# First group's maxima over the first chunk's keys, moved into the projection of a gated cross-attention block

### What is the reference?

```python
H = 16; D = C // H; scale = D ** (-0.5)
qkv = (x @ w_qkv.T).reshape(B, N, 3, H, D).transpose(2, 0, 3, 1, 4)
q, k, v = (qkv[0], qkv[1], qkv[2])
kv = context.reshape(B, N_c, 2, H, D).transpose(2, 0, 3, 1, 4)
k = jnp.concatenate([kv[0], k], axis=2)
v = jnp.concatenate([kv[1], v], axis=2)
attn = jnp.einsum('bhnd,bhmd->bhnm', q * scale, k)
attn = jax.nn.softmax(attn, axis=-1)
out = jnp.einsum('bhnm,bhmd->bhnd', attn, v)
return out.transpose(0, 2, 1, 3).reshape(B, N, C) @ w_proj.T + b_proj
```

### What does the change do?

The 16 maxima of the first group's first 512 queries over its first 512 keys are made during chunks 2 and 3 of the projection, between the units and the values; they use the PSUM banks of the transposes. For that the first group's loads are parted: the queries of the first half and the keys of the context and of the first chunk are loaded once chunk 0 is stored, the rest once the keys and queries that it needs of chunk 1 are stored. The prologue begins at the 17th maximum, and goes over the second chunk's keys alone. The rows of ones of the first key buffer are filled before the last third parts of the projection, those of the second behind the first negation; the wait of GpSimd for the stores now stands behind that negation.

```diff
@@ -1507,6 +1507,8 @@
 
     e.loaded = [sem(f"at_loaded{u}") for u in range(2)]
     e.q2_loaded = [sem(f"at_q2_loaded{u}") for u in range(2)]
+    e.ones_set = sem("at_ones_set")
+    e.first_loaded, e.max_raw, e.max_done = sem("at_first_loaded"), sem("at_max_raw"), sem("at_max_done")
     e.unit_done = unit_done
     U = 4
     CH = NTOK // HB
@@ -1531,6 +1533,10 @@
 
         third_parts(-1, CL)
         for c in range(CH):
+            if c == CH - 1:
+                pool.wait_ge(unit_done, 4 * CH)
+                nc.gpsimd.memset(e.k_aug[0][QROWS:AROWS, :, :], 1.0).then_inc(e.ones_set, 1)
+                pool.wait_ge(e.ones_set, 1)
             third_parts(c, HB)
 
     def sync(sp):
@@ -1543,11 +1549,10 @@
             sp.dma_start(kp[n % DK, :, n // DK, :, 0:CL], e.parts[1][:, n, :, 0:CL]).then_inc(stored[1][n], 16)
         for c in range(CH - 1):
             store_chunk(e, sp, c)
-            if (c + 1) * HB == S:
-                for n in range(4):
-                    sp.wait_ge(stored[0][n], 16 * (c // 2 + 1))
-                    sp.wait_ge(stored[1][n], 16 * (1 + (c + 1) // 2))
-                load_group(e, sp, 0, 0)
+            if c == 0:
+                load_first_half(e, sp)
+            if c == 1:
+                load_second_half(e, sp)
 
     def tensor(pe):
         for n, (src, rows, dst) in enumerate(wturn):
@@ -1569,10 +1574,22 @@
                     last = nc.tensor.transpose(ps[:, XB + i % 2, k * P:(k + 1) * P], e.xn_a[:, u, k * P:(k + 1) * P], e.ident[:])
                 last.then_inc(xT_raw, 1)
 
+        def first_maxima(places):
+            for pos in places:
+                if pos == 0:
+                    pe.wait_ge(xT_ready, NTILE)
+                    pe.wait_ge(e.first_loaded, 16 * 2 * len(QB))
+                if pos >= 2:
+                    pe.wait_ge(e.max_done, pos - 1)
+                t, h = divmod(pos, GH)
+                nc.tensor.matmul(ps[:, XB + pos % 2, :], e.q_aug[0][0:QROWS, 0, h, t * P:(t + 1) * P],
+                                 e.k_aug[0][0:QROWS, h, CL:CL + HB], start=True, stop=True).then_inc(e.max_raw, 1)
+
         turn(0)
         for c in range(CH):
             for u in range(U):
                 i = c * U + u
+                first_maxima(EARLY_VALUES.get((c, u), ()))
                 pe.wait_ge(xT_ready, i + 1)
                 if i >= 2:
                     pe.wait_ge(v_done, i - 1)
@@ -1586,6 +1603,7 @@
                 for k in range(DK):
                     last = nc.tensor.matmul(ps[:, UB + n, :], e.wqkvT[:, k, n * P:(n + 1) * P], e.xT_a[:, c % 2, k, :], start=(k == 0), stop=(k == DK - 1))
                 last.then_inc(unit_raw, 1)
+                first_maxima(EARLY_UNITS.get((c, n), ()))
 
     def scalar(act):
         for n, (src, rows, dst) in enumerate(wturn):
@@ -1673,9 +1691,16 @@
             v.scalar_tensor_tensor(e.left[:, n, 0:w], ps[:, UB + n, 0:w], SCALE[n // DK] if c >= 0 else 1.0, e.parts[c % 2][:, n, 0, 0:w],
                                    ALU.mult, ALU.subtract).then_inc(left1, 1)
 
+        def first_maxima(places):
+            for pos in places:
+                t, h = divmod(pos, GH)
+                dve.wait_ge(e.max_raw, pos + 1)
+                v.tensor_reduce(e.mx[:, 0, h, t, 0:1], ps[:, XB + pos % 2, :], AX.X, ALU.max).then_inc(e.max_done, 1)
+
         def values(c):
             for u in range(U):
                 i = c * U + u
+                first_maxima(EARLY_VALUES.get((c, u), ()))
                 dve.wait_ge(v_raw, i + 1)
                 v.tensor_copy(e.v_all[:, i // TPB, 1 + i % TPB, :], ps[:, VB + i % 2, 0:D]).then_inc(v_done, 1)
 
@@ -1692,13 +1717,16 @@
             if c + 2 < CH:
                 combined(c + 2, (i, i + 1))
             left(c, 0, HB)
+            first_maxima(EARLY_UNITS.get((c, 0), ()))
             if c + 2 < CH:
                 combined(c + 2, (i + 2,))
             left(c, 1, HB)
+            first_maxima(EARLY_UNITS.get((c, 1), ()))
             if c + 2 < CH:
                 combined(c + 2, (i + 3,))
-            left(c, 2, HB)
-            left(c, 3, HB)
+            for n in (2, 3):
+                left(c, n, HB)
+                first_maxima(EARLY_UNITS.get((c, n), ()))
             if c + 2 < CH:
                 shifts(c + 2)
             if c + 1 < CH:
@@ -1725,10 +1753,14 @@
     return g // (NGRP // B), g % (NGRP // B)
 
 
+def group_sources(e):
+
+    return (e.qp.rearrange("c (g h r) t -> c g r h t", h=GH, r=HD), e.kp.rearrange("c (g h r) b t -> c g r h b t", h=GH, r=HD))
+
+
 def load_group(e, sp, g, u):
 
-    qv = e.qp.rearrange("c (g h r) t -> c g r h t", h=GH, r=HD)
-    kv = e.kp.rearrange("c (g h r) b t -> c g r h b t", h=GH, r=HD)
+    qv, kv = group_sources(e)
     b, gg = batch_of(g)
     for n, (cq, ck) in enumerate(zip(QB, KB)):
         rows = slice(n * HD, (n + 1) * HD)
@@ -1738,11 +1770,42 @@
         sp.dma_start(e.q_aug[u][n * HD:(n + 1) * HD, 1, :, :], qv[cq, gg, :, :, bass.ds(b * S + HB, HB)]).then_inc(e.q2_loaded[u], 16)
 
 
+def load_first_half(e, sp):
+
+    qv, kv = group_sources(e)
+    for sem, count in ((e.qkv_stored[1][0], 16), (e.qkv_stored[0][0], 16), (e.qkv_stored[0][DK], 16)):
+        sp.wait_ge(sem, count)
+    for n, (cq, ck) in enumerate(zip(QB, KB)):
+        rows = slice(n * HD, (n + 1) * HD)
+        sp.dma_start(e.q_aug[0][rows, 0, :, :], qv[cq, 0, :, :, 0:HB]).then_inc(e.first_loaded, 16)
+        sp.dma_start(e.k_aug[0][rows, :, 0:CL + HB], kv[ck, 0, :, :, 0, 0:CL + HB]).then_inc(e.first_loaded, 16)
+
+
+def load_second_half(e, sp):
+
+    qv, kv = group_sources(e)
+    for sem in (e.qkv_stored[1][0], e.qkv_stored[1][DK]):
+        sp.wait_ge(sem, 32)
+    for n, ck in enumerate(KB):
+        sp.dma_start(e.k_aug[0][n * HD:(n + 1) * HD, :, CL + HB:KEYS], kv[ck, 0, :, :, 0, CL + HB:KEYS]).then_inc(e.loaded[0], 16)
+    for n, cq in enumerate(QB):
+        sp.dma_start(e.q_aug[0][n * HD:(n + 1) * HD, 1, :, :], qv[cq, 0, :, :, HB:S]).then_inc(e.q2_loaded[0], 16)
+
+
+def loads_of(g, u):
+
+    return (next_of(g, u) + 1) * (2 * 16 * len(QB)) - (16 * len(QB) if u else 0)
+
+
 def load_w2(e, eng, ex):
     w = e.a["L1_ffn_w2"][ex:ex + W2_TURN]
     eng.dma_start(e.w2b[0:IA, ex:ex + W2_TURN, 0, :], w[:, 0:IA].rearrange("e p d -> p e d")).then_inc(e.w2_in, 16)
     eng.dma_start(e.w2b[0:IB, ex:ex + W2_TURN, 1, :], w[:, IA:I1].rearrange("e p d -> p e d")).then_inc(e.w2_in, 16)
 
+
+EARLY = 16
+EARLY_UNITS = {(2, 0): (0,), (2, 1): (1, 2), (2, 2): (3,), (2, 3): (4, 5), (3, 0): (8, 9), (3, 1): (10, 11), (3, 2): (12, 13), (3, 3): (14, 15)}
+EARLY_VALUES = {(3, 1): (6,), (3, 3): (7,)}
 
 STEPS = 2 * MT
 HT = TPB // 2
@@ -1764,8 +1827,9 @@
     nc, ps, sem = e.nc, e.ps, e.sem
     loaded, q2_loaded = e.loaded, e.q2_loaded
     max_in = [sem(f"at_max_in{c}") for c in range(2)]
-    v_ready, ones_set, psum_set = sem("at_v_ready"), sem("at_ones_set"), sem("at_psum_set")
-    max_raw, max_done, misc_raw, misc_done = (sem("at_" + n) for n in ("max_raw", "max_done", "misc_raw", "misc_done"))
+    v_ready, ones_set, psum_set = sem("at_v_ready"), e.ones_set, sem("at_psum_set")
+    max_raw, max_done = e.max_raw, e.max_done
+    misc_raw, misc_done = sem("at_misc_raw"), sem("at_misc_done")
     rows_max, neg_ready, negT_ready = sem("at_rows_max"), sem("at_neg_ready"), sem("at_negT_ready")
     step, carrier = sem("at_step"), sem("at_carrier")
     s_raw, p_ready, pv_done = sem("at_s_raw"), sem("at_p_ready"), sem("at_pv_done")
@@ -1773,6 +1837,8 @@
     half_out, half_inverted, half_done = (sem("at_half_" + n) for n in ("out", "inverted", "done"))
     MAXB, NMAXB, SB, NSB, AB, MB = 0, 3, 3, 3, 6, 7
     PARTS = len(QB)
+    assert EARLY == GH * HT
+    first_order = [(0, 2 * th) for th in range(GH * HT)] + [(0, 2 * th + 1) for th in range(GH * HT)] + [(1, n) for n in range(BEFORE)]
     TURN_FIRST = MAXES + BEFORE // 2 - 1
 
 
@@ -1913,12 +1979,12 @@
             ins.then_inc(half_done, 1)
 
         values(0, 0)
+        pool.wait_ge(v_ready, MT)
+        negate(0, 0)
         projections_stored(pool)
-        pool.wait_ge(v_ready, MT)
-        for u in range(2):
-            g_.memset(e.k_aug[u][QROWS:AROWS, :, :], 1.0).then_inc(ones_set, 1)
-            pool.wait_ge(ones_set, u + 1)
-        negate(0, 0)
+        pool.wait_ge(neg_ready, 1)
+        g_.memset(e.k_aug[1][QROWS:AROWS, :, :], 1.0).then_inc(ones_set, 1)
+        pool.wait_ge(ones_set, 2)
         for i in range(NTILE):
             last = g_.tensor_tensor(e.x[:, i, :], e.x[:, i, :], e.bproj, ALU.add)
         last.then_inc(bias_added, 1)
@@ -1954,6 +2020,8 @@
 
             th, k = divmod(n, 2)
             t, h = divmod(th, GH)
+            if isinstance(g, int) and g == 0 and c == 0 and pos == EARLY:
+                pe.wait_ge(max_done, EARLY)
             if pos >= NMAXB:
                 pe.wait_ge(max_done, before + (pos - NMAXB + 1))
             elif pos == 0 and not (isinstance(before, int) and before == 0):
@@ -2005,9 +2073,9 @@
         odds.at(0)
```

(12 more changed lines are left out.)

### Where does the old version spend its time?

The page is one execution under the profiler, slowest core; times in us unless marked ns, Lnnn a source line. Parts: engine busy times, 40 slices in busy tenths (PEclk is TensorE's granted clock), DMA queues, the critical chain, the costliest instruction groups (busy, mean ns, idle before and its releaser), DMA issues. The chain is left out here.

```text
span 1276.2 us, 23792 instructions
## 1 busy us (share of the span) xinstructions
PE 1121.9 (88%) x6987; PEld 741.3 (58%) x6988; DVE 742.0 (58%) x1996; ACT 604.6 (47%) x1445; POOL 337.4 (26%) x537
## 2 busy tenths in 40 slices
PE   4866999999996889999999999999762799999990
PEld 2756999999995532333333333332351599998980
DVE  6561222222225678888888888883168575554556
ACT  2641122121223524777777777777553433333335
POOL 2002222222211266011110111101000565434745
PEclk9957999999997977999999999999885699999995
DMA  5456667667655273042140430404410599999974
GB/s 151 161 181 221 237 214 232 228 216 242 212 181 152 99 150 53 2 53 34 21 53 2 53 45 9 53 1 106 94 66 25 147 305 295 279 273 264 309 256 143
DMA packets 145438, 185.59 MB, mean 145 GB/s; under 512 B 18182, under 2 KB 119552, under 8 KB 145210
## 3 DMA queue, kind: packets, MB, share of 16 engines
q1 hardware_dynamic: 131658, 151.20, 43.1%
q0 software_dynamic: 11376, 31.08, 8.1%
q10 hardware_dynamic: 2304, 2.10, 0.5%
HBM read 141.29 MB, written 42.83 MB: 144 GB/s over the span
## 5 line engine op out<-in xcount | busy, mean ns | idle before, releaser
L2121 DVE TENSOR_REDUCE arena<-ps 128x1 f32<-128x512 f32 x512 | 327.7, 683 | 57.6 <-PE ps L1961 54.4
L2092 ACT ACTIVATE arena<-ps 128x512 f32<-128x512 f32 (+1 forms) x576 | 301.4, 598 | 125.1 <-PE ps L2002 124.2
L2002 PE MATMUL ps<-arena 99*128 99x512 bf16 (+1 forms) x576 | 215.1, 386 | 3.1 <-ACT arena L2092 2.7
L1961 PE MATMUL ps<-arena 96*128 96x512 bf16 x512 | 203.8, 400 | 4.6 <-DVE arena L2121 3.1
L2002 PEld LDWEIGHTS ps<-arena 99*128 99x128 bf16 (+1 forms) x576 | 56.9, 101 | 172.4 <-ACT arena L2092 138.3
L1991 PE MATMUL ps<-arena 128*17 128x512 f32 (+1 forms) x1152 | 151.6, 598 | 2.1 <-ACT arena L2092 1.0
L1100 PEld LDWEIGHTS ps<-scratch,arena 128*128 128x128 f32 x1248 | 148.2, 195 | 3.6 <-issue 1.7
L1100 PE MATMUL ps<-scratch,arena 128*128 128x128 f32 x1248 | 148.7, 279 | 1.1 <-ACT scratch L1134 1.1
L1305 PE MATMUL ps<-scratch,arena 128*128 128x128 f32 x1140 | 146.0, 279 | 2.6 <-issue 2.5
L1113 PE MATMUL ps<-arena,scratch 128*128 x624 | 141.0, 379 | 0.0
L1305 PEld LDWEIGHTS ps<-scratch,arena 128*128 128x128 f32 x1140 | 137.8, 195 | 3.2 <-issue 3.2
(11 more groups left out here) (336 smaller groups left out, 1318.4 us busy)
## 6 DMA issues: line engine op xcount, KB each, us to landing
arena<-in_L_ffn_W SPq DMA_DIRECT2D x47, 1024.0 KB, 5.5
arena<-in_L_ffn_w SPq DMA_DIRECT2D x190, 192.0 KB
y<-arena SPq DMA_DIRECT2D x38, 320.0 KB
y<-ysb SPq DMA_DIRECT2D x95, 128.0 KB
arena<-k_parts SPq DMA_DIRECT2D x48, 137.6 KB, 5.3
arena<-q_parts SPq DMA_DIRECT2D x96, 64.0 KB, 4.7
arena<-y SPq DMA_DIRECT2D x16, 256.0 KB, 5.9
arena<-in_L_ffn_w SPq DMA_DIRECT2D x8, 512.0 KB, 10.6
```

Source lines behind the costliest of these rows:

```text
L1961: nc.tensor.matmul(ps[:, MAXB + pos % NMAXB, :], e.q_aug[u][0:QROWS, c, h, t * P:(t + 1) * P], e.k_aug[u][0:QROWS, h, CL + k * HB:CL + (k ...
L2002: nc.tensor.matmul(ps[0:rows, SB + n % NSB, :], e.k_aug[u][0:AROWS, h, k0:k0 + rows], e.q_aug[u][0:AROWS, c, h, :], start=True, stop=True) ...
L2092: nc.scalar.activation(e.prob[s % 2][0:rows, h, :], ps[0:rows, SB + (s * GH + h) % NSB, :], ACT.Exp).then_inc(p_ready, 1)
L2121: v.tensor_reduce(e.mx[:, c, h, t, k:k + 1], ps[:, MAXB + pos % NMAXB, :], AX.X, ALU.max).then_inc(max_done, 1)
```

### How long did it take before?

| | us |
|---|---|
| median of three runs (lowest to highest) | 1279.58 (1276.84 to 1282.48) |
| profiled execution, its own time | 1277.89 |
| its span | 1276.2 |
| projection, chunks 2 and 3 | 442 to 461.5 |
| prologue of the attention, to the first score | 461.5 to 490 |
| busy over the span: PE (TensorE) | 1121.9 (88%) |
| busy over the span: DVE (VectorE) | 742.0 (58%) |
| busy over the span: ACT (ScalarE) | 604.6 (47%) |
| busy over the span: POOL (GpSimd) | 337.4 (26%) |

### Did it help?

The kernel needs nearly the same time, 0.41% less.

| | before | after |
|---|---|---|
| median, us (12 runs each) | 1278.43 | 1272.29 |
| lowest to highest, us | 1274.60 to 1282.48 | 1269.49 to 1276.57 |
| ratio, 95% interval | | 0.9959 (0.9945 to 0.9974) |
| profiled execution, its own time, us | 1277.89 | 1270.72 |
| its span, us | 1276.2 | 1269.0 |

The kernel became 6.1 us faster by the medians (their quotient is 0.9952). The ratio over all runs, 0.9959, stands for 5.2 us, and its interval reaches from 3.3 to 7.0 us.

What follows compares the result with a forecast made beforehand. TensorE was taken to bound the projection, VectorE the serial prologue after it. Terms: -9.6 (maxima removed) + 5.4 (projection) + 0.8 (late negation) + 0.5 (loads) = -2.9 us, so 1279.6 becomes about 1276.5 us, range 1271 to 1281.

Steps and rivals of the forecast that it cites:

- a change within 0.5%: Whole kernel: time within 0.5% of before, chance 0.81; faster by over 0.5% had 0.13, slower by over 0.5% 0.06.
- The prologue is serial and VectorE sets it; 16 maxima less take away 9.6 us.: Prologue, first maximum to row maximum: 20.8 us falls to about 11.2 us, 9.6 us less, with 16 of 32 maxima removed.
- The projection gives back 5.4 us, since TensorE has no room there.: Projection's last two chunks: 16 matmuls 3.4 us, last two early maxima 1.2, handover 0.3, delayed value matmuls 0.5; 5.4 us.
- The first half's loads come about 0.5 us late.: Before the first early maximum: loads land 5.3 us after issue, just in time or about 0.5 us late.
- the terms up to there: Up to the first score: 9.6 us removed, 5.4 us given back in the projection, 0.5 us for late loads.
- strongest way to a slower kernel: Projection: first half's loads queue behind stores, land 5 us or more late, TensorE stands; about 1283 us.
- The fill behind the first negation makes the second negation 0.8 us late.: GpSimd: 3.8 us fill moves behind first negation, where it waited 2.99 us; next negation about 0.8 us late, TensorE waits.
- Everything behind follows in series.: After the prologue: the summed change of -2.9 us carries through to the kernel's end, giving about 1276.5 us.

### Why was the prediction right in direction and at half the size?

The measured outcome is 1272.29 us, 6.1 us less than 1278.43 (the ratio of 0.9959 stands for 5.2 us, interval 3.3 to 7.0); forecast were 1276.5 us, 2.9 us less than 1279.58, with a change within 0.5% as the likeliest. That came true narrowly: 0.41% by the ratio, 0.48% by the medians. The main cause is that 16 of the 32 maxima left the serial prologue: the first score comes 4.1 us earlier, counted from the first matmul of the projection's third chunk of 512 tokens (47.6 us in both traces of the kernel before, 43.5 us in both of the changed kernel). That matmul is the first mark below; the second is the transpose by which TensorE turns the negated maxima of the group's second 512 queries. With the maxima alone put back and everything else of the change kept, the first score came at 47.6 us again and the kernel took 0.9999 times the time before (0.9984 to 1.0014).

- *The prologue is serial and VectorE sets it; 16 maxima less take away 9.6 us.* Right: 20.82 us from the first maximum to the row maximum became 11.30, 9.5 us less.
- *The projection gives back 5.4 us, since TensorE has no room there.* Right: from the first mark to the first maximum of the prologue 19.16 us became 24.56. Of this the 16 matmuls, 0.21 us apart, are 3.4 us, and the rest is waiting. The Trainium skill ("TensorE: Matmul & The Clock Gate", section "Wait — 56ns, not 53.3ns?") gives 215.7 ns from start to start for a warm matmul of 512 columns; the 0.21 us between the maxima in the trace agrees.
- *The first half's loads come about 0.5 us late.* Wrong: the first early maximum waited for no load. This puts the gain at the first score at 4.1 us rather than the 3.7 that the terms up to there gave. The forecast's strongest way to a slower kernel, loads 5 us late behind the stores, did not come either.
- *The fill behind the first negation makes the second negation 0.8 us late.* This was the term that failed as a fixed price. In one trace it cost 1.1 us, in another nothing: it depends on when the second 512 queries' row maximum comes, and that on TensorE's clock. TensorE waited 1.68 us for the second negation in one trace of the changed kernel and 0.57 in the other. With two matmuls added per maximum, and so with the first steps behind the first score at full clock, it waited 3.35 us; with the fill alone put back in front of the first negation it waited 0.58 us.
- *Everything behind follows in series.* True of the work, but the forecast left out the clock. It falls to 1.2 GHz early in the prologue and came back 4.2 us after the first score in one execution of the changed kernel and 12.9 us after it in another; that row maximum came 19.1 us after the first score in the one and 23.1 us in the other. With two more matmuls per maximum, which kept the clock at full level through the prologue, it came 17.4 us after the first score in the kernel before, and that kernel was 3.1 us faster (ratio 0.9977, 0.9963 to 0.9991), although the first score came 1.0 us later. The stretch between the two marks was therefore 66.1 us in one trace of the changed kernel and 69.0 in another, against 69.2 and 69.5 before.

The 3.1 us that the first pair of traces shows between those marks, close to the 2.9 forecast, are thus partly luck: the second pair shows 0.5 us, and the steady part is the 4.1 us up to the first score. The rest of the 7.2 us between the first two profiled spans lies outside: 1.0 us ahead of the first mark, where two traces of the same changed kernel differ by as much, and 3.0 us behind the second, where the second trace of the kernel before was as short (760.6 us) as those of the changed one (761.6 and 760.2).

What stays open is the 1 to 2 us by which the medians (6.1 us, and 5.2 us when repeated against 1277.41) exceed 4.1 us. The intervals hold 4.1 us, and a kernel compared with itself came out at 1.0017. The mean granted clock of each timed execution bounds what an earlier return of the clock can add: it is 0.9232 over 41 executions of the kernel before and 0.9270 over 22 of the changed one. The lower level is half the clock, so by an estimate from these the share missing to 1, doubled, is the share of the span spent there: 196 and 186 us. Of the 10 us less, 8 to 10 lie ahead of the first score in the traces (26.3 and 25.5 us at the lower clock there became 16.2 and 17.8), where VectorE sets the pace and the prologue became shorter. That leaves 0 to 2 us for what follows, where 1 us at the lower clock cost about 0.4 us. So by this estimate an earlier return explains 1 us at most, and nothing in the runs tells the rest from scatter.

### What carries over to other kernels?

Moving work from a serial prologue into a stretch that another engine bounds was worth a difference here, not the work: 0.60 us of VectorE per maximum (9.5 us over 16) against 0.34 us given back (5.4 us over 16), of which 0.21 us is TensorE's matmul and the rest waiting. Something pushed off the path on an engine with a chain of its own, such as the fill behind the negation, returns where that chain next meets the path, and by how much depends on how fast the rest runs. Where two traces disagree outside the stretch that was changed, take a second trace of each before explaining it, and see where the traced executions stand among the timed ones.

### What did the runs show of the hardware?

TensorE's clock fell to 0.50 between 0 and 2.9 us after the first maximum of the prologue in every run without added matmuls. Just ahead TensorE had stood idle for 1.46 us (kernel before) or 1.96 us (changed kernel); from that first maximum to the fall it was busy 1.59 of 2.15 us in one trace of the kernel before and 2.05 of 2.70 us in one of the changed kernel, with short waits for VectorE. It then stayed at 0.50 for 12.9 us behind the first score with TensorE busy 12.73 us of them in one execution of the changed kernel, and for 4.2 us with TensorE busy 4.02 us in another of the same program. No run shows what decides between the two.

What the lower clock cost can be read behind the first score, where the same work follows in every kernel. The second 512 queries' row maximum came 17.4 us after the first score at full clock, in both kernels with the added matmuls. It came 19.1 us after it where the clock returned 4.2 us after the score, 22.1 where it returned 10.8 us after, and 23.1 where it returned 12.9 us after: about 0.4 us lost for each us at 1.2 GHz.

The Trainium skill ("TensorE: Matmul & The Clock Gate", section "What's actually happening") says that the throttled state is the default and that activity releases it. The traces agree that the level follows what TensorE does, since two more matmuls per maximum kept it at 1.00 through the prologue of the kernel before; why it stayed low through 12.9 us that were nearly all busy, neither the traces nor that sentence show.

The same two matmuls made the changed kernel no faster than the kernel before with them (1275.10 against 1274.02 us). TensorE had waited 1.96 us just ahead, the clock was low when they began, and at 1.2 GHz they themselves set the pace: 1.28 us for the three matmuls of a maximum, against 0.61 us of VectorE. Behind the late fill TensorE then waited 3.35 us for the second negation.

A fill of 3 partitions by 4408 bf16 elements took GpSimd 3.77 us, as long as about six reductions of 128 x 512 on VectorE (0.60 us each).
